# Attention scores from two fp32r parts of Q and K, two heads in the two row halves of TensorE, and rope without a shuffle

### What is the reference?

```python
h = layernorm(x)
q, k, v = [(h @ W.T).reshape(b, n, 16, 16).transpose(0, 2, 1, 3) for W in (Wq, Wk, Wv)]
q, k = rope(q), rope(k)          # rope: t * cos + rot * sin
...
x1, x2 = (t[..., ::2], t[..., 1::2])
rot = jnp.stack([-x2, x1], axis=-1).reshape(t.shape)
...
scores = einsum('bhqd,bhkd->bhqk', q, k) / 16 + causal_mask
x = x + einsum('bhqk,bhkd->bhqd', softmax(scores), v).transpose(0, 2, 1, 3).reshape(b, n, 256) @ Wo.T + bo
h = layernorm(x)
gates = top_2_softmax(cosine(h, centroids) + h @ w_route.T)
out = x + einsum('bse,bsed->bsd', gates, einsum('bseh,ehd->bsed', gelu(einsum('bsd,edh->bseh', h, w1) + b1), w2) + b2)
```

### Which lines change?

Q and K are split in two fp32r parts instead of three bf16 ones, and a score is the sum of three products of parts, 48 rows instead of 96. Two heads lie side by side, in rows 0 to 47 and 64 to 111, and their score matmuls follow one another on the two row halves. The columns of Wq and Wk are put in an order in which the two members of a rope pair lie in the two blocks of 128 columns, at the same partition, so that rope is four products and two sums and differences of whole blocks. Parts of 2 x 4 bytes per value are stored instead of 3 x 2; the loads of a group keep their count and size. The first group's load is issued in three portions behind three chunks instead of one behind the second of the last batch. Buffers that were views of two shared tensors become tensors of their own. The bound on scores uses whole blocks of the Gram matrix; two loops of the branch not taken are unrolled.

```diff
-R = 6
-QPART = (0, 0, 1, 1, 0, 2)
-KPART = (0, 1, 0, 1, 2, 0)
+R = 3
+QPART = (0, 0, 1)
+KPART = (0, 1, 0)
 PRODUCTS = ((0, 0), (0, 1), (1, 0))
+SIDES = 2
+PAIRS = JH // SIDES
+ROWS = P // SIDES
...
-        parts_dram = nc.dram_tensor("parts_dram", (3, 2, B, D, N), BF16, kind="Internal").ap()
+        parts_dram = nc.dram_tensor("parts_dram", (2, 2, B, D, N), F32, kind="Internal").ap()
...
+            groups = [Heads(at_top, qkv_loaded[0], 0)]
+            with ExitStack() as s1:
+                project(nc, s1, x, wqkv, cos, sin, head_mask, ident_sb, bank, parts_dram, v_dram, groups[0],
+                        parts_stored, v_stored, bounded)
+            groups.append(Heads(at_top, qkv_loaded[1], 1))
+            weights = ExpertWeights(sb, sem)
+            chunks = ChunkInputs(sb, [sem(f"c_att_loaded{u}") for u in range(2)], x, att_dram)
...
+    def __init__(self, sb, loaded, u):
+        self.q = sb(f"b_q{u}", [P, PAIRS, N], F32R)
+        self.k = sb(f"b_k{u}", [P, PAIRS, N], F32R)
+        self.v = sb(f"b_v{u}", [P, NKB, JH, 2 * HD])
...
-LOADS = 2 * R + 1
+LOADS = 2 * SIDES * R + 1
...
+def qk_loads(sp, heads, parts_dram, b, g):
+    for to, picked, q in ((heads.q, QPART, 0), (heads.k, KPART, 1)):
+        for side in range(SIDES):
+            for r, part in enumerate(picked):
+                row = side * ROWS + r * HD
+                by_head = parts_dram[part, q, bass.ds(b, 1)].rearrange("o (d g j s) t -> s d (o g) j t", g=NG, j=PAIRS, s=SIDES)
+                yield to[row:row + HD, :, :].bitcast(F32), by_head[side, :, bass.ds(g, 1)].rearrange("d o j t -> d (o j) t")
...
-            sp.dma_start(to[r * HD:(r + 1) * HD, :, :],
-                         parts_dram[part, q, bass.ds(b, 1), g * JH * HD:(g + 1) * JH * HD, :]
-                         .rearrange("o (j d) t -> d (o j) t", d=HD)).then_inc(heads.loaded, 16)
...
+    parts = [sb(f"a_parts{u}", [P, 2, NT, CH], F32R) for u in range(2)]
+    v_sb = [sb(f"a_v{u}", [P, TT, H, 2 * HD]) for u in range(2)]
...
-            def preload(sp):
-
-                for u in range(2):
-                    sp.wait_ge(parts_stored[u], 16 * 6 * (NC // 2 + 1))
-                    sp.wait_ge(v_stored[u], 16 * TT * (NC // 2 + 1))
-                load_heads(sp, heads, parts_dram, v_dram, 0, 0)
+            def preload(sp, c):
+
+                if c == 0:
+                    for u in range(2):
+                        sp.wait_ge(parts_stored[u], 16 * STORES * (NC // 2 + 1))
+                        sp.wait_ge(v_stored[u], 16 * TT * (NC // 2 + 1))
+                if c < 3:
+                    for n, (to, source) in enumerate(qk_loads(sp, heads, parts_dram, 0, 0)):
+                        if n % 3 == c:
+                            sp.dma_start(to, source).then_inc(heads.loaded, 16)
+                if c == 2:
+                    load_v(sp, heads, v_dram, 0, 0)
...
-                    wait_alone(sp, part2_ready, done(n) * 2 - 1 + q, passed)
-                    for i in range(3):
+                    wait_alone(sp, part_low, done(n) * 2 - 1 + q, passed)
+                    for i in range(2):
                         sp.dma_start(parts_dram[i, q, bass.ds(b, 1), :, c * CH:(c + 1) * CH]
                                      .rearrange("o (k p) t -> p (o k) t", p=P),
-                                     parts[u][:, i, KD * q:KD * (q + 1)]).then_inc(parts_stored[u], 16)
+                                     parts[u][:, i, KD * q:KD * (q + 1)].bitcast(F32)).then_inc(parts_stored[u], 16)
...
+            def high(n, u, q):
                 of = slice(KD * q, KD * (q + 1))
-                if i == 0:
-                    act.wait_ge(rot_ready[q], n + 2)
-                    nc.scalar.copy(parts[u][:, 0, of], rot[u][:, of]).then_inc(part0_ready, 1)
-                else:
-                    act.wait_ge(rest_ready, n * 2 + q + 1)
-                    nc.scalar.copy(parts[u][:, 1, of], rest[:, of]).then_inc(part1_ready, 1)
-
-            def q_parts(n, u, earlier):
-                act.wait_ge(parts_stored[u], 16 * 6 * earlier)
-                part(0, n, u, 0)
+                act.wait_ge(rot_ready[q], n + 2)
+                nc.scalar.copy(parts[u][:, 0, of], rot[u][:, of]).then_inc(part_high, 1)
...
-            def rests(n, u, q):
+            def low(n, u, q):
                 of = slice(KD * q, KD * (q + 1))
-
-                pool.wait_ge(part0_ready, n * 2 + q + 1)
-                nc.gpsimd.tensor_tensor(rest[:, of], rot[u][:, of], parts[u][:, 0, of],
-                                        ALU.subtract).then_inc(rest_ready, 1)
-
-            def last_part(n, u, q):
-                of = slice(KD * q, KD * (q + 1))
-                pool.wait_ge(part1_ready, n * 2 + q + 1)
-                nc.gpsimd.tensor_tensor(parts[u][:, 2, of], rest[:, of], parts[u][:, 1, of],
-                                        ALU.subtract).then_inc(part2_ready, 1)
-
-            def beginning(n, u):
-                rests(n, u, 0)
-                pool.wait_ge(halves_ready, n + 2)
-                nc.gpsimd.tensor_tensor(rot[u][:, KD:], cosed[1][:], swapped[1][:], ALU.add).then_inc(rot_ready[1], 1)
-                last_part(n, u, 0)
-
-            beginning(0, 0)
+                pool.wait_ge(part_high, n * 2 + q + 1)
+                nc.gpsimd.tensor_tensor(parts[u][:, 1, of], rot[u][:, of], parts[u][:, 0, of].bitcast(F32),
+                                        ALU.subtract).then_inc(part_low, 1)
+
+            def k_rotated(n, u):
+                pool.wait_ge(qk_read[1], n + 2)
+                nc.gpsimd.tensor_tensor(rot[u][:, KD], cosed[1][:, 0], sined[1][:, 1], ALU.subtract)
+                nc.gpsimd.tensor_tensor(rot[u][:, KD + 1], cosed[1][:, 1], sined[1][:, 0], ALU.add).then_inc(rot_ready[1], 1)
+
+            low(0, 0, 0)
+            k_rotated(0, 0)
...
-                wait_alone(dve, qk_summed, n * 2 + q + 1, passed)
-                nc.vector.stream_shuffle(swapped[q][:], bank[:, 2 + KD * q:2 + KD * (q + 1), :],
-                                         [i ^ 1 for i in range(32)]).then_inc(rope_step, 1)
-                nc.vector.tensor_tensor(cosed[q][:], bank[:, 2 + KD * q:2 + KD * (q + 1), :], table(cos_sb),
-                                        ALU.mult).then_inc(qk_read[q], 1)
-                dve.wait_ge(rope_step, n * ROPE_STEPS + q + 1)
-                ins = nc.vector.tensor_tensor(swapped[q][:], swapped[q][:], table(sin_sb), ALU.mult)
-                if q == 1:
-                    ins.then_inc(halves_ready, 1)
-                    return
-                ins.then_inc(q_step, 1)
-                dve.wait_ge(q_step, n + 1)
-                nc.vector.tensor_tensor(rot[u][:, 0:KD], cosed[0][:], swapped[0][:], ALU.add).then_inc(rot_ready[0], 1)
+                dve.wait_ge(qk_summed, n * 2 + q + 1)
+                projected = bank[:, 2 + KD * q:2 + KD * (q + 1), :]
+                nc.vector.tensor_tensor(cosed[q][:], projected, table(cos_sb), ALU.mult)
+                nc.vector.tensor_tensor(sined[q][:], projected, table(sin_sb), ALU.mult).then_inc(qk_read[q], 1)
+                if q == 0:
+                    dve.wait_ge(qk_read[0], n + 2)
+                    nc.vector.tensor_tensor(rot[u][:, 0], cosed[0][:, 0], sined[0][:, 1], ALU.subtract)
+                    nc.vector.tensor_tensor(rot[u][:, 1], cosed[0][:, 1], sined[0][:, 0], ALU.add).then_inc(rot_ready[0], 1)
...
-                        for h in range(2):
-                            j = 2 * (m % 2) + h
-                            mm = pe.matmul(slot(m)[:, h, off:CH], k_sb[u][:, j, kb * P:(kb + 1) * P],
-                                           q_sb[u][:, j, c * CH + off:(c + 1) * CH], start=True, stop=True)
+                        for side in range(SIDES):
+                            of = slice(side * ROWS, side * ROWS + R * HD)
+                            mm = pe.matmul(slot(m)[:, side, off:CH], k_sb[u][of, m % PAIRS, kb * P:(kb + 1) * P],
+                                           q_sb[u][of, m % PAIRS, c * CH + off:(c + 1) * CH], start=True, stop=True)
...
-    def from_shared(place):
-
-        memory, size = shared[place // 8], TT * D
-        place %= 8
-        return memory[:, place * size:(place + 1) * size].rearrange("p (t d) -> p t d", t=TT)
+    def rows(name):
+        return [sb(f"c_{name}{u}", [P, TT, D]) for u in range(2)]
 
     att_sb, x_sb = chunks.att_sb, chunks.x_sb
     att = [[sb(f"c_att{u}{i}", [P, KD, CH], F32R) for i in range(2)] for u in range(2)]
-    x2 = [from_shared(4 + u) for u in range(2)]
-    xn = [from_shared(10 + u) for u in range(2)]
-    xnT32 = [from_shared(12 + u).rearrange("p t d -> p (t d)").rearrange("p (k t) -> p k t", k=KD) for u in range(2)]
+    x2, xn, acc, y = rows("x2"), rows("xn"), rows("acc"), rows("y")
...
-    row = np.arange(P) % HD // 2
+    row = np.arange(P) // H
     cos = np.cos(angle).astype(np.float32).T[row]
-    sin = np.sin(angle).astype(np.float32).T[row] * np.where(np.arange(P) % 2 == 0, -1, 1).astype(np.float32)[:, None]
```

(105 more changed lines are left out.)

30 lines of the change are left out of this document (9 added, 21 removed).

### What does the profiler show before the change?

How to read it: one execution, slowest core, us unless ns; L and a number is a source line. 1 busy time by engine, 2 the same in 40 slices (tenths; PEclk the granted TensorE clock), 3 DMA queues, 4 the chain that set the end, 5 groups by cost and what they waited for, 6 DMA issues and landing times. The chain is left out here.

```text
span 2014.1 us, 37603 instructions
## 1 busy us (share of the span) xinstructions
PE 1794.1 (89%) x11815; PEld 858.4 (43%) x11815; DVE 996.7 (49%) x1785; ACT 1465.9 (73%) x1875; POOL 829.6 (41%) x795
## 2 busy tenths in 40 slices
PE   5677736999999999999999999999966999999998
PEld 4555531222222222222222222222215888888887
DVE  6888864233323323323323323323324878877877
ACT  3544535998998997998988988989964556556554
POOL 2777663323323323323323322332324655555552
PEclk8888877999998998999999999999987999999999
DMA  4666689066056156245236326425101122122110
GB/s 138 188 190 195 194 161 222 11 95 93 14 84 94 21 77 93 30 70 93 39 60 93 49 51 94 61 49 82 51 7 42 33 62 62 31 62 62 31 42 32
DMA packets 120842, 159.21 MB, mean 79 GB/s; under 512 B 11452, under 2 KB 97636, under 8 KB 118372
## 3 DMA queue, kind: packets, MB, share of 16 engines
q1 hardware_dynamic: 120676, 157.11, 37.6%
HBM read 98.35 MB, written 58.72 MB: 78 GB/s over the span
## 5 line engine op out<-in xcount | busy, mean ns | idle before, releaser
L783 ACT ACTIVATE b_probs<-bank 128x1024 f32<-128x1024 f32 (+3 forms) x1280 | 1043.7, 916 | 110.9 <-PE bank L740 102.4
L797 POOL TENSOR_TENSOR b_probs<-b_probs,b_tri 128x256 f32<-128x256 f32 x512 | 367.6, 742 | 810.4 <-ACT b_probs L783 810.3
L740 PE MATMUL bank<-shared 96*128 96x512 bf16 (+3 forms) x2560 | 608.4, 358 | 71.6 <-issue 61.1
L756 PE MATMUL bank<-b_probs,shared 128*32 128x512 f32 (+3 forms) x5120 | 611.9, 551 | 10.5 <-POOL b_probs L797 10.5
L740 PEld LDWEIGHTS bank<-shared 96*128 96x128 bf16 x2560 | 190.9, 99 | 678.3 <-ACT b_probs L783 488.7
L813 DVE COPY b_o<-bank 128x512 f32<-128x512 f32 x64 | 44.3, 692 | 789.8 <-PE bank L756 789.8
L1445 DVE SCALAR_TENSOR_TENSOR shared<-bank,c_gates,shared 128x256 f32<-128x256 f32 x512 | 217.9, 474 | 67.5 <-PE bank L1158 67.4
L1303 POOL TENSOR_TENSOR c_hid<-shared,c_hid 128x512 fp32r<-128x512 f32 x128 | 165.4, 1294 | 193.1 <-ACT c_hid L1250 193.0
L819 DVE RECIPROCAL b_sums<-b_sums 128x512 f32<-128x512 f32 x64 | 214.6, 3353 | 2.2
L1147 PE MATMUL bank<-c_xnT,c_w 128*128 128x512 f32 x768 | 203.4, 402 | 8.0 <-DVE c_xnT L1345 8.0
L1247 ACT ACTIVATE shared<-bank,c_b 128x512 f32<-128x512 f32 x128 | 88.4, 690 | 165.9 <-PE bank L1147 165.2
(11 more groups left out here) (116 smaller groups left out, 1256.4 us busy)
## 6 DMA issues: line engine op xcount, KB each, us to landing
shared<-parts_dram SPq DMA_DIRECT2D x192, 256.0 KB, 13.9
parts_dram<-shared SPq DMA_DIRECT2D x96, 256.0 KB, 2.6
v_dram<-shared SPq DMA_DIRECT2D x64, 256.0 KB, 3.0
shared<-v_dram SPq DMA_DIRECT2D x16, 1024.0 KB, 25.3
a_x<-x SPq DMA_DIRECT2D x16, 512.0 KB, 3.9
att_dram<-b_on SPq DMA_DIRECT2D x256, 32.0 KB, 2.6
shared<-att_dram SPq DMA_DIRECT2D x16, 512.0 KB, 4.7
shared<-x SPq DMA_DIRECT2D x16, 512.0 KB, 5.5
```

Of the source, the lines that this page charges most:

```text
L740: mm = pe.matmul(slot(m)[:, h, off:CH], k_sb[u][:, j, kb * P:(kb + 1) * P], q_sb[u][:, j, c * CH + off:(c + 1) * CH], start=True, stop=True)
L756: mm = pe.matmul(bank[2 * HD * j:2 * HD * (j + 1), 6 + c % 2, off:CH], v_sb[u][:, kb, j, :], probs[(2 * n + j // 2) % PB][:, j % 2, off:CH ...
L783: nc.scalar.activation(probs[m % PB][:, :, off:CH], slot(m)[:, :, off:CH], ACT.Exp, scale=1.0 / HD).then_inc(probs_ready, 1)
L797: nc.gpsimd.tensor_tensor(probs[m % PB][:, :, off:off + P], probs[m % PB][:, :, off:off + P], tri_sb[:], ALU.mult).then_inc(probs_masked, 1)
```

### How long did it take before?

| What | Value |
|---|---|
| median of 3 runs | 2014.2 us (2010.17 to 2016.14) |
| profiled execution, its span | 2014.1 us |
| PE busy | 1794.1 us (89%) |
| ACT busy | 1465.9 us (73%) |
| DVE busy | 996.7 us (49%) |
| POOL busy | 829.6 us (41%) |
| DMA | 159.21 MB, mean 79 GB/s |
| mean granted TensorE clock | 0.944 |

### Did it help?

Faster: a run takes 3.8% less time than it did.

The kernel takes 1935.9 us after the change (median of 4 runs, 1934.5 to 1941.1) against 2012.2 us before (4 runs, 2007.3 to 2016.1): ratio 0.9619, 95% interval 0.9595 to 0.9643. That is faster by 76 us; 114 us were forecast, and the time lies inside the range.

A forecast was written before the change was run, and what follows sets the result against it. ScalarE was taken to bound the attention's full steps, VectorE the projection. 2014 - 65 (attention) - 42 (projection) - 12 (preload) = 1895 us, raised to 1900 for the clock; 1845 to 1975 us in 8 cases of 10.

The forecast's parts named there:

- 42 us for two shuffles and a cheaper sine product: Projection, VectorE: shuffles of 1.32 us each go, sine products take 1.21 instead of 1.53 us; 52 us, counted as 42.
- 12 us for the spread load: Between projection and attention, TensorE nearly idle and DMA full: spreading the preload should return about 12 us.
- may also ease: Projection: GpSimd loses two passes, which may also ease VectorE's 2.50 us sum; no gain counted.
- long runs of full steps: Attention: ScalarE already busy 19.84 us of 20.00, so faster scores are worth nothing there.
- 65 of its 102.4 us of waits: Attention, short diagonal steps and turns between chunks: 65 us of ScalarE's waits for score matmuls come back, 37 stay.
- The pair of score matmuls: Attention: two heads' scores side by side in two row halves take about 0.3 us instead of 0.48.
- a lower clock: A less busy TensorE may be granted a lower clock; forecast raised from 1895 to 1900 us.
- The slower outcome: Attention: halves do not overlap, 2560 matmuls add 0.06 us each, 154 us; kernel near 2114 us; slower by over 0.3%: 0.07.
- exposed weight load: Attention, within the slower case: some 0.04 us on top of 0.26 us for each fp32r score matmul.

### Why the forecast had the right side and a gain too large

**The projection was right in sum.** The forecast counted 42 us for two shuffles and a cheaper sine product on VectorE, and 12 us for the spread load; the first exponential came 51.5 us earlier. That the sums agree is partly luck: the projection itself gave 51 us (from the first to the last weight load of Q and K 248.4 before, 197.6 after) and the gap behind it 1.2 us. Two causes were tried alone: with the two shuffles put back on VectorE 21.4 us of the projection returned, with a GpSimd pass per half chunk put back 28.5 us. Together that is 49.9 of the 50.8 us, though it was not tried whether they add up: at the first exponential the two returned 17.3 and 26.7 us, in the kernel's time 15 and 28 us. The third term, the sine product that now reads PSUM (1.21 instead of 1.53 us, twice per chunk), was not tried alone.

**The larger of the two was only a remark.** The forecast said that fewer GpSimd passes "may also ease" VectorE's 2.50 us sum, and gave it no microseconds. The pass put back left GpSimd idle for 26 of 140 us and still cost 28 us of kernel time (1964.1 against 1935.9), because VectorE's two additions over SBUF tiles took 2.23 and 2.83 us beside it, and 1.33 and 0.68 without. The Trainium skill, "SBUF — State Buffer", section "Who interferes with whom", says that a VectorE instruction with two SBUF inputs contends with a GpSimd instruction that reads SBUF, and that one with at most one SBUF input, outside its two-port modes, does not. This trace agrees: the products with one input in PSUM took 1.21 us with and without the added pass. How long the wait is shows in the timeline after the change, with a VectorE instruction over 4 columns that reads two SBUF tiles:

```profile
127.02 2.37 POOL L425 TENSOR_TENSOR a_parts<-a_rot,a_parts 128x1024 fp32r<-128x1024 f32 x1 [2.37 <-ACT a_parts L375]
127.06 2.35 DVE L468 SCALAR_TENSOR_TENSOR a_shift<-a_mv,a_rstd 128x4 f32<-128x4 f32 x1
```

It starts 0.04 us behind the start of a GpSimd pass and ends 0.02 us behind its end. At 2.37 us in each of 16 chunks (an estimate: 38 us) it is still VectorE's costliest group in the projection.

**The shuffles gave less than their length.** 2 x 1.31 us per chunk would be 42 us in 16 chunks; 21.4 us came back with them. Without them VectorE is busy 124.86 of 140 us and waits 12.9 us for x, while the DMA share is 0.86; with them it is busy 137.91 us. So part of their length fills a wait; what holds x back was not isolated.

**The 12 us for spreading the load were too much.** With the load in one piece the stretch from the last projection weight load to the first score was 4.6 us longer (43.8 against 39.2 us, one trace each; the kernel's time leaves 3 to 19 us). About 5 us is what the spread gives there, and against the kernel before only 1.2 us are left, since the rest of the change costs some 3 us there. What costs them was not isolated.

**The attention was sized in the wrong place, and this is the step that failed.** The forecast said that long runs of full steps could give nothing, as ScalarE was 19.84 us busy of 20.00, and that 65 of its 102.4 us of waits would be recovered at the diagonal steps and turns between chunks, a share for which it gave no row. It was the reverse: the waits stayed (98.7 us), and the wide steps went from 0.96 to 0.90 us per exponential. A busy time is the union of records, and these overlap: exponentials of 1.03 us that started every 0.96 us covered the time without a hole although the engine could start one every 0.90 us. The sign stood in the trace of before: right behind a turn of the attention's loop, where scores were in store, the exponentials already started 0.91 us apart (ten of them from 476.2 to 484.4 us), while TensorE needed 1.96 us for a step of two.

**The array did what was expected of it.** The pair of score matmuls was forecast at 0.30 us; with exponentials cut to three quarters off the diagonal, TensorE took 0.67 us for two pairs, 0.33 us each, and a step 1.66 us. At half the clock the two pairs took 1.15 us in two row halves and 2.00 us when all read one half. The Trainium skill, "TensorE: Matmul & The Clock Gate", "Part 3: Packing small matmuls — row/col tiling", says that matmuls placed in different row groups of the array run concurrently; these runs agree. ScalarE's pitch of 0.90 us caps what comes of it: with the shorter exponentials the attention spanned 1055.3 instead of 1153.7 us.

**The narrow steps did not get faster.** Timelines of the two narrowest diagonal steps of a chunk, before and then after:

```profile
390.28 0.61 PE L740 MATMUL bank<-shared 96*128 96x256 bf16 x4
390.82 0.16 PEld L756 LDWEIGHTS bank<-b_probs,shared 128*32 128x32 f32 x8 [0.21 <-POOL b_probs L797]
...
391.82 0.40 PE L740 MATMUL bank<-shared 96*128 96x128 bf16 x4
392.14 0.16 PEld L756 LDWEIGHTS bank<-b_probs,shared 128*32 128x32 f32 x8
```
```profile
407.47 0.44 PEld L728 LDWEIGHTS bank<-b_q,b_k 48*128 48x128 f32 x4 [0.84 <-ACT b_probs L771]
407.47 0.63 PE L728 MATMUL bank<-b_q,b_k 48*128 48x256 f32 x4
408.03 0.16 PEld L744 LDWEIGHTS bank<-b_probs,b_v 128*32 128x32 f32 x8
...
409.03 0.44 PE L728 MATMUL bank<-b_q,b_k 48*128 48x128 f32 x4
409.40 0.16 PEld L744 LDWEIGHTS bank<-b_probs,b_v 128*32 128x32 f32 x8
```

Four scores of 256 columns took 0.54 us and take 0.56 us, of 128 columns 0.32 and 0.37 us (from the first score to the outputs' first load). A weight load's record grew from 99 to 195 ns, and the four loads cover 0.44 of the 0.56 us; that the loads are the cause is argued from this, not tried. So the diagonal, where the forecast put its 65 us, is where the new scores have no advantage.

**The clock took some of it, as feared, but elsewhere.** The forecast added 5 us to its time for a lower clock. The wide steps kept 1.00. But behind each of the seven turns of the attention's loop the half clock lasted 10.2 to 20.5 us, mostly 17.1, where it had lasted 6.8 or 10.2 us, with TensorE busy all the while. From the starts of the exponentials, the first two chunks behind the seven turns took 157.9 us in all instead of 148.4 us, where the faster wide steps alone would have made it some 3 us less. With 64 rows in each half in place of 48 they took 146.8 us, the stretches fell to 6.8 or 10.2 us and the attention from 1153.7 us, or 1147.5 to 1149.9 us in three other runs with 48 rows, to 1139.4 us.

**The sum.** Between the turns, the four chunks of a group fell from 68.8 to 66.1 us, some 44 us in 16 groups. Of these about 13 us went to the half clock behind the turns, 3 us to the turns themselves (45.9 to 48.5 us for seven) and 4 us to the first two groups; 24.4 us remained in place of 65 (28 to 31 us in the three other runs with the same attention, against the one trace of before). The main cause of the measured gain is thus the projection's VectorE, relieved of the shuffles and of GpSimd's second pass (51 us), and after it the wide steps of the attention, which went from TensorE's pace to ScalarE's (24 us net). The slower outcome that the forecast named, 2114 us with halves that do not overlap and 0.30 us for each score matmul, did not come about; the 0.04 us in it for an exposed weight load came from no row. With one half alone a score took 0.50 us at half the clock, its weight load included.

### What carries over to other kernels?

Read the slack of a pipelined engine from the distance between starts, and compare it with the smallest distance seen where work was in store; a busy share of 99% can hide 6%. Before taking work off one of VectorE and GpSimd, list what the other reads from SBUF at the same time: the pass removed on one can be worth more on the other. And when a matmul is made shorter, price its narrow forms apart, where the weight load stays.

### What did the runs show of the hardware that was not expected?

How long TensorE stays at half its clock (1.2 of 2.4 GHz) behind a gap of 3.2 to 3.5 us differed with the rows its score matmuls read, though it was busy nearly throughout in all cases: 6.8 or 10.2 us with 96 bf16 rows in one matmul, 10.2 to 20.5 us with two fp32r halves of 48, again 6.8 or 10.2 us with two halves of 64. With 48 rows of one half alone it stayed at 0.50 over a window of 500 us in which TensorE was busy 497 us, and the kernel took 2970.5 us, in one run. Which property of the matmuls the clock goes by was not isolated.
